# The stage of routed heads, with batches in pairs, head numbers read from SBUF and weights loaded by two queues

### What does this kernel compute?

```python
def _L2_ffn_ref(x, Wq, bq, Wk, bk, Wv, bv, Wr, br, Wo, bo):
    N_HEAD, N_ACTIVE, D_MODEL, D_ATTN = (16, 4, 128, 64)
    B, S, D = x.shape
    H, K, dh = (N_HEAD, N_ACTIVE, D_ATTN)
    dist = jax.nn.softmax(jnp.mean(x @ Wr + br, axis=1), axis=-1)
    top_vals, top_idx = jax.lax.top_k(dist, K)
    sparse = jnp.zeros_like(dist).at[jnp.arange(B)[:, None], top_idx].set(top_vals)
    gates_all = jax.nn.softmax(sparse, axis=1)
    g = jnp.take_along_axis(gates_all, top_idx, axis=1)[:, :, None, None]
    def proj(W, b):
        return (x @ W + b).reshape(B, S, H, dh).transpose(0, 2, 1, 3)
    Q, Kt, V = (proj(Wq, bq), proj(Wk, bk), proj(Wv, bv))
    idx = top_idx[:, :, None, None]
    Qk = jnp.take_along_axis(Q, idx, axis=1) * g
    Kk = jnp.take_along_axis(Kt, idx, axis=1) * g
    Vk = jnp.take_along_axis(V, idx, axis=1) * g
    scores = jnp.einsum('bksd,bktd->bkst', Qk, Kk) / jnp.sqrt(jnp.float32(dh))
    attn = jax.nn.softmax(scores, axis=-1)
    out = jnp.einsum('bkst,bktd->bksd', attn, Vk)
    out = out.transpose(0, 2, 1, 3).reshape(B, S, K * dh)
    return out @ Wo + bo
...
x = x + _L2_ffn_ref(_layernorm(x, axis=-1), ...)
```

### Which lines change?

The stage's main part is rewritten for pairs of batches, without a hardware loop. The head numbers are copied once from DRAM to one SBUF row; SyncE's queue loads heads 0 and 1 of both batches of a pair, GpSimd's queue heads 2 and 3; there are three weight buffers of a pair each. GpSimd gathers the biases of q and k in a tile of its own, so that VectorE adds them with one instruction per batch. TensorE reads x in place, without GpSimd's copy. Scores of even and odd heads lie in two PSUM tiles and are turned in place in them. The router before it is as it was.

Below is the core of the diff; of the removed lines it keeps those on the loads and on the projections and copies of q and k.

```diff
-        w = [st.sb(f"w{j}", [128, R, WC]) for j in range(2)]
+        PAIRS, NW = B // 2, 3
+        SP_HEADS = [(k, r) for k in range(2) for r in range(2)]
+        POOL_HEADS = [(k, r) for k in range(2) for r in range(2, R)]
+        w = [st.sb(f"w{j}", [128, 2, R, WC]) for j in range(NW)]
+        idxs = st.sb("idxs", [1, B * 8], mybir.dt.uint32)
...
+        qk_ps = [st.ps(f"qk{k}", [128, BANK]) for k in range(2)]
+        s_ps = [st.ps(f"s{x}", [128, BANK]) for x in range(2)]
+        v_ps, z_ps, zT_ps, o_ps = (st.ps(n, [128, BANK]) for n in ("v", "z", "zT", "o"))
...
-        def weights_by(b, j):
-
-            return 8 * R * (b - j) + 16 * R
-
-        def batches(eng, body):
-            body(0, 0, True, False)
-            with eng.Fori(0, (B - 2) // 2) as i:
-                body(2 * i + 1, 1, True, True)
-                body(2 * i + 2, 0, True, True)
-            body(B - 1, 1, False, True)
+        def wait_weights(eng, p):
+            eng.wait_ge(w_by_sp[p % NW], 16 * len(SP_HEADS) * (p // NW + 1))
+            if POOL_HEADS:
+                eng.wait_ge(w_by_pool[p % NW], 16 * len(POOL_HEADS) * (p // NW + 1))
+
+        def load(eng, p, heads, landed):
+
+            if p >= NW:
+                eng.wait_ge(v_copied, p - NW + 1)
+            for k, r in heads:
+                at = (2 * p + k) * 8 + r
+                head = eng.value_load(idxs[0:1, at:at + 1], min_val=0, max_val=H - 1)
+                eng.dma_start(w[p % NW][:, k, r, :], I["L2_ffn_heads"][bass.ds(head, 1), :, :].rearrange("a p n -> p (a n)")).then_inc(landed[p % NW], 16)
+
+        def columns(p, k):
+            return slice((2 * p + k) * S, (2 * p + k + 1) * S)
+
+        def half(x):
+            return slice(64 * x, 64 * x + 64)
 
         @block.sync
         def _(sp):
+            sp.dma_start(idxs[:, :], idx_dram.rearrange("b n -> (b n)").unsqueeze(0)).then_inc(idx_in, 16)
             sp.dma_start(wo_sb[:, :, :], I["L2_ffn_Wo"]).then_inc(loaded, 16)
             sp.dma_start(bo_sb[:, :], I["L2_ffn_bo"]).then_inc(loaded, 16)
-
-            def load(b, j):
-                for r in range(R):
-                    head = sp.value_load(idx_dram[bass.ds(b, 1), r:r + 1], min_val=0, max_val=H - 1)
-                    sp.dma_start(w[j][:, r, :], I["L2_ffn_heads"][bass.ds(head, 1), :, :].rearrange("a p n -> p (a n)")).then_inc(w_in[j], 16)
-
-            load(0, 0)
-            load(1, 1)
-
-            def next_load(b, j):
-                sp.wait_ge(v_copied, b - 1)
-                sp.sem_inc(passed, 1)
-                load(b, j)
-
-            with sp.Fori(0, (B - 2) // 2) as i:
-                next_load(2 * i + 2, 0)
-                next_load(2 * i + 3, 1)
+            sp.wait_ge(idx_in, 16)
+            for p in range(PAIRS):
+                load(sp, p, SP_HEADS, w_by_sp)
 
         @block.gpsimd
         def _(pool):
-            def copy_x(b, j):
-                after(pool, v_full, b - 1)
-                nc.gpsimd.tensor_copy(xs[j][:, :], src[:, bass.ds(b * S, S)]).then_inc(xs_ready, 1)
-
-            copy_x(0, 0)
-            copy_x(1, 1)
-            with pool.Fori(0, (B - 2) // 2) as i:
-                copy_x(2 * i + 2, 0)
-                copy_x(2 * i + 3, 1)
+            def gather_bias(p):
+                wait_weights(pool, p)
+                after(pool, qk_copied, 2 * (p - 1))
+                for k in range(2):
+                    for x in range(2):
+                        m = nc.gpsimd.tensor_copy(bias[p % 2][half(x), k, :, :],
+                                                  w[p % NW][half(x), k, x::2, Q0 + d:K0 + d + 1:K0 - Q0].rearrange("p r n -> p n r"))
+                m.then_inc(bias_ready, 1)
+
+            pool.wait_ge(idx_in, 16)
+            for p in range(NW):
+                load(pool, p, POOL_HEADS, w_by_pool)
+            gather_bias(0)
+            for p in range(PAIRS):
+                if p + 1 < PAIRS:
+                    gather_bias(p + 1)
+                if p + NW < PAIRS:
+                    load(pool, p + NW, POOL_HEADS, w_by_pool)
...
-            def project_qk(b, j):
-                pe.wait_ge(w_in[j], weights_by(b, j))
-                after(pe, k_copied, 4 * b)
-                pe.wait_ge(xs_ready, b + 1)
-                for n, c0 in enumerate((Q0, K0)):
-                    for r in range(R):
-                        rows, at = slice(64 * (r % 2), 64 * (r % 2) + 64), (2 * n + r // 2) * S
-                        m = nc.tensor.matmul(qk_ps[rows, at:at + S], w[j][:, r, c0:c0 + d], xs[j][:, :], start=True, stop=True)
-                m.then_inc(qk_full, 1)
-
...
+            def project_qk(p):
+                wait_weights(pe, p)
+                after(pe, qk_copied, 2 * p)
+                for k in range(2):
+                    for n, c0 in enumerate((Q0, K0)):
+                        for r in range(R):
+                            at = (2 * n + r // 2) * S
+                            m = nc.tensor.matmul(qk_ps[k][half(r % 2), at:at + S], w[p % NW][:, k, r, c0:c0 + d], src[:, columns(p, k)],
+                                                 start=True, stop=True)
+                    m.then_inc(qk_full, 1)
+
+            def project_v(p):
+                after(pe, v_copied, p)
+                for k in range(2):
+                    m = nc.tensor.matmul(v_ps[0:S, k * R * d:(k + 1) * R * d], src[:, columns(p, k)], w[p % NW][:, k, :, V0:V0 + d],
                                          start=True, stop=True)
+                m.then_inc(v_full, 1)
+
+            def scores(p):
+                after(pe, prT_ready, 2 * p)
+                for k in range(2):
+                    pe.wait_ge(qk_copied, 2 * p + k + 1)
+                    for r2 in range(2):
+                        for x in range(2):
+                            at = (2 * k + r2) * S
+                            m = nc.tensor.matmul(s_ps[x][0:S, at:at + S], qkT[p % 2][half(x), k, r2, :], qkT[p % 2][half(x), k, 2 + r2, :],
+                                                 start=True, stop=True)
                 m.then_inc(s_full, 1)
 
+            def turn(p, x):
+                pe.wait_ge(exp_done, 8 * p + 4 * x + 4)
+                for n in range(4):
+                    m = nc.tensor.transpose(s_ps[x][0:S, n * S:(n + 1) * S], pr[:, x, n, :], G["ident"][0:S, 0:S])
                 m.then_inc(turned, 1)
 
+            def values(p):
+                pe.wait_ge(v_copied, p + 1)
+                after(pe, z_step, 3 * p)
+                for x in range(2):
+                    pe.wait_ge(prT_ready, 2 * p + x + 1)
+                    for k in range(2):
+                        for r2 in range(2):
+                            at = (k * R + 2 * r2 + x) * d
+                            m = nc.tensor.matmul(z_ps[0:S, at:at + d], prT[:, x, 2 * k + r2, :], v[p % 2][:, k, 2 * r2 + x, :],
+                                                 start=True, stop=True)
                 m.then_inc(z_full, 1)
 
+            def turn_z(p):
+                pe.wait_ge(z_step, 3 * (p + 1))
+                after(pe, zT_ready, p)
+                for k in range(2):
+                    for n in range(2):
+                        m = nc.tensor.transpose(zT_ps[:, (2 * n + k) * S:(2 * n + k + 1) * S], z[:, (2 * k + n) * 128:(2 * k + n + 1) * 128],
+                                                G["ident"][0:S, 0:S])
                 m.then_inc(z_turned, 1)
 
+            def project_out(p):
+                pe.wait_ge(zT_ready, p + 1)
+                after(pe, o_added, p)
+                for n in range(2):
+                    m = nc.tensor.matmul(o_ps[:, 0:2 * S], wo_sb[:, n, :], zT[:, n, :], start=(n == 0), stop=(n == 1))
                 m.then_inc(o_full, 1)
 
+            project_qk(0)
+            project_v(0)
+            for p in range(PAIRS):
+                scores(p)
+                if p >= 1:
+                    turn_z(p - 1)
+                if p + 1 < PAIRS:
+                    project_qk(p + 1)
+                if p >= 1:
+                    project_out(p - 1)
+                turn(p, 0)
+                turn(p, 1)
+                if p + 1 < PAIRS:
+                    project_v(p + 1)
+                values(p)
+            turn_z(PAIRS - 1)
+            project_out(PAIRS - 1)
...
         @block.scalar
         def _(act):
+            def softmax(p, x):
+                act.wait_ge(low_step, 4 * p + 2 * x + 2)
+                after(act, turned, 2 * (p - 1) + x + 1)
+                for k in range(2):
+                    for r2 in range(2):
+                        r, at = 2 * r2 + x, (2 * k + r2) * S
+                        nc.scalar.activation(pr[:, x, 2 * k + r2, :], s_ps[x][0:S, at:at + S], ACT.Exp, bias=low[:, k, r:r + 1],
+                                             scale=g2[0:S, 2 * p + k, r:r + 1], accum_out=tot[:, k, r:r + 1]).then_inc(exp_done, 1)
...
+            for p in range(PAIRS):
+                if p >= 1:
+                    after(act, z_step, 3 * (p - 1) + 1)
+                softmax(p, 0)
```

(165 more changed lines are left out.)

### What did one profiled run look like?

The page is one execution under the profiler, slowest core; times in us unless marked ns, Lnnn a source line. Parts: engine busy times, 40 slices in busy tenths (PEclk is TensorE's granted clock), DMA queues, the critical chain, the costliest instruction groups (busy, mean ns, idle before and its releaser), DMA issues. The chain is left out here.

```text
span 7879.7 us, 190136 instructions
## 1 busy us (share of the span) xinstructions
PE 6686.8 (85%) x74861; PEld 4111.4 (52%) x74861; DVE 4501.1 (57%) x10642; ACT 3936.3 (50%) x9411; POOL 1381.5 (18%) x922
## 2 busy tenths in 40 slices
PE   7979999997989799999988987787669866777787
PEld 4535555664446366666654445454445534555542
DVE  5758888873456577777753335534437634555531
ACT  4745666662146466666643336542227624555531
POOL 1221111110012234334410002200002202112100
PEclk9988999998999899999989997798559977889886
DMA  0015555540000355555510000052110006666600
GB/s 23 1 58 163 159 153 152 165 130 20 0 11 1 90 156 153 146 157 158 155 43 27 0 6 0 0 183 77 45 41 2 1 30 202 177 177 183 181 27 12
DMA packets 287037, 682.90 MB, mean 87 GB/s; under 512 B 113657, under 2 KB 153078, under 8 KB 279374
## 3 DMA queue, kind: packets, MB, share of 16 engines
q1 hardware_dynamic: 286286, 672.33, 29.6%
HBM read 413.78 MB, written 242.88 MB: 83 GB/s over the span
## 5 line engine op out<-in xcount | busy, mean ns | idle before, releaser
L974 DVE CUSTOM_DVE_ANT_0 s4x_junk<-s4x_ps_ring,s4x_maskb 100x482 f32<-100x482 f32 (+1 forms) x1536 | 929.1, 656 | 332.3 <-PE s4x_ps_ring L705 314.8
L977 DVE TENSOR_REDUCE s1x_seg_max<-s1x_ps_ring 100x1 f32<-100x482 f32 (+1 forms) x1536 | 915.0, 651 | 236.9 <-PE s1x_ps_ring L705 212.6
L896 ACT ACTIVATE s4x_p<-s4x_ps_sc 128x800 f32<-128x800 f32 x768 | 637.0, 837 | 230.3 <-PE s4x_ps_sc L758 229.1
L977 DVE TENSOR_REDUCE s10x_seg_max<-s10x_ps_ring 100x1 f32<-100x482 f32 (+1 forms) x768 | 467.1, 653 | 475.1 <-PE s10x_ps_ring L705 465.6
L896 ACT ACTIVATE s1x_p<-s1x_ps_sc 128x800 f32<-128x800 f32 x768 | 629.7, 836 | 142.4 <-PE s1x_ps_sc L758 137.0
L705 PE MATMUL s1x_ps_ring<-s1x_kst,s1x_qmax 48*100 48x482 bf16 (+1 forms) x1536 | 444.8, 408 | 96.3 <-DVE s1x_seg_max L977 74.7
L705 PE MATMUL s4x_ps_ring<-s4x_kst,s4x_qmax 48*100 48x482 bf16 (+1 forms) x1536 | 412.7, 400 | 33.3 <-DMA s4x_kst<-k_parts 15.9
L371 DVE TENSOR_TENSOR s5f_hid<-s5f_acted,s5f_ps_wt 128x400 f32<-128x400 f32 x288 | 163.9, 571 | 329.4 <-ACT s5f_acted L348 217.9
L776 PE MATMUL s1x_ps_zps<-s1x_p,s1x_v 128*32 128x100 f32 x12288 | 348.7, 254 | 1.7 <-issue 1.6
L776 PE MATMUL s4x_ps_zps<-s4x_p,s4x_v 128*32 128x100 f32 x12288 | 344.5, 252 | 2.0 <-issue 2.0
L758 PE MATMUL s1x_ps_sc<-s1x_qst,s1x_kst 51*128 51x100 bf16 x6144 | 336.2, 207 | 1.6 <-ACT s1x_p L896 1.3
(11 more groups left out here) (668 smaller groups left out, 14750.9 us busy)
## 6 DMA issues: line engine op xcount, KB each, us to landing
k_parts<-s1x_k SPq DMA_DIRECT2D x192, 384.0 KB, 4.9
s1x_kst<-k_parts SPq DMA_DIRECT2D x256, 288.0 KB, 4.9
k_parts<-s4x_k SPq DMA_DIRECT2D x192, 384.0 KB, 5.3
s4x_kst<-k_parts SPq DMA_DIRECT2D x256, 288.0 KB, 5.0
k_parts<-s10x_k SPq DMA_DIRECT2D x192, 384.0 KB, 4.1
s10x_kst<-k_parts SPq DMA_DIRECT2D x64, 1152.0 KB, 7.4
s7xa_ctx<-in_ctx SPq DMA_DIRECT2D x32, 768.0 KB, 4.3
s1x_ctx<-in_ctxT SPq DMA_DIRECT2D x32, 722.0 KB, 5.0
```

The lines of the kernel that those rows point to most:

```text
L896: nc.scalar.activation(p[g % NP][:, :, :], sc[g % 2][:, :, 0:4 * S], ACT.Exp, scale=scale).then_inc(exp_done, 1)
L974: nc.vector.tensor_tensor_reduce(junk[((3 * pair + sg) * X + x) % 2][:, 0:w], bank[0:S, 0:w], maskb[bj][:, at:at + w], 1.0, -3.0e38, ALU.a ...
L977: nc.vector.tensor_reduce(top, bank[0:S, 0:w], AX.X, ALU.max).then_inc(ring_dve, 1)
```

### How long did it take before?

| | us |
|---|---|
| median of 3 runs | 7869.26 |
| lowest, highest | 7866.73, 7894.56 |
| profiled execution | 7881.51 |
| its span in the trace | 7879.7 |
| stage of routed heads after the router, in the trace | about 5480 to 5856 |

### What happened to the run time?

Change in run time: -2.9%.

| | before | after |
|---|---|---|
| median, us | 7871.10 (7866.73 to 7894.56, 4 runs) | 7648.59 (7638.00 to 7653.88, 4 runs) |
| ratio to before, 95% interval | 1 | 0.971 (0.9688 to 0.9732) |
| profiled execution, its span | 7881.51, 7879.7 | 7653.88, 7652.2 |

The kernel is 222.5 us faster. The two spans differ by 227.5 us, and nearly all of it lies in the changed stage: from the first load of head weights to the last add to x it took 5480.75 to about 5862.4 us before, 381.7 us, and takes 5482.12 to 5639.9 us now, 157.8 us.

What follows compares the result with a forecast made beforehand. Weight loads bound the routed heads (376 us); afterwards a pair's chain would. 16 x 10.5 us plus 20 us is 188 us, so 7869 - 188 = 7681 us, put at 7690 for clock waver; range 7640 to 7770 us.

Steps and rivals of the forecast that it cites:

- a chain inside each pair: Routed heads, at full clock: dependent steps from scores to values bind each pair, together 10.3 us, above 7.2 us of matmuls.
- the handovers inside a pair: Routed heads: passing work between the steps of a pair's chain was put at 1.5 us, as a term of its own.
- The sum: Routed heads: 16 pairs of 10.5 us plus 20 us of fill and drain, 188 us in place of 376.
- the eight exponentials with the copy of z: Chain of a pair: eight exponentials of about 0.42 us, 3.4 us, and the copy of z, 0.5 us.
- the odd heads' transposes and their copy: Chain of a pair: transposes and their copy were put at 1.3 us.
- the waver of the clock: TensorE's clock may waver in the routed heads, so the kernel's 7681 us was raised to 7690.
- The stage's end before: End of the routed heads in the kernel before, whose 32 batches were taken as some 376 us.
- four loads at 1.2 us: Weight loads of the routed heads: four per queue and pair were put at 4.7 us, off the path.
- the exponential of 0.42 us: Chain of a pair: each of eight exponentials was put at about 0.42 us, 3.4 us in all.
- The rival: GpSimd's queue issues weight loads slowly, 6 us each: 24 us a pair, kernel 7897 us; chance of slower 0.03.
- the density alone: TensorE in the routed heads: dense packing should lift the clock to full, as in a stage 85.40% busy at 1.00.

Runs made afterwards that it cites:

- the kernel with one queue: The kernel after with all eight weight loads of a pair on SyncE's queue, unrolled, GpSimd only gathering biases; 7662.73 us, ratio 0.9733.

### Why was the prediction right, and where its terms were off?

**The forecast, 7690 us in a range of 7640 to 7770, held the measured 7648.6 us, near its lower end; the direction and the mechanism were right.** It said that the stage of routed heads was paced by the loads of its weights, that two unrolled queues would take them off the path, that TensorE, packed more densely, would get its full clock, and that a chain inside each pair would then set the pace. All are seen: TensorE's wait for weights fell from 126.4 to 10.9 us, the granted clock rose from 0.50 to 0.99, and a pair of batches takes 8.67 us where two batches took 23.2 (5486.7 to 5846.0 us for 31 batches before).

**The main cause is two limits in a row.** The first is the pace of the loads: in its hardware loop SyncE issued one every 2.93 us on average, four per batch, 11.7 us where a batch took 11.6. With these loads unrolled and nothing else changed the kernel took 7778.3 us, 95 us of the 222; with the loop kept and the head numbers read from SBUF it took 7781.9 us. With everything of the change but the loads, which went back into a loop on one queue reading DRAM, it took 7842.2 us, 31 us better than before, and about that much is accounted for by the loads that lie outside the loop in that form (an estimate: 24 more loads than before, at 1.3 us in place of 2.9). So without faster loads the rest of the change brings little or nothing of its own, and with them it brings some 129 us more. It is not a sum of parts: the second limit came into sight only once the first was gone.

**The second limit is the chain of one batch, run mostly at half clock.** With the whole stage unrolled but still one batch at a time, the kernel took 7766.6 us, a batch 8.35 us, and the granted clock was 0.57, mostly 1.2 GHz, with TensorE busy 81% of the time. Matmuls without a reader, put in TensorE's waits, raised the clock to 1.00 and gave 7709.1 us. The change itself, 7648.6 us, is 60 us below that at the same clock. In steps, each kernel against the kernel before measured beside it: 95 us by the pace of the loads, 4 by unrolling the other engines (not clear of noise), 61 by the clock, 62 by the pairs with their wider instructions, three buffers and second queue. In the traces the stage, from its first load to its last add, goes from 381.7 us to 291.7, 280.9, 223.3 and 157.8, which makes the steps 90, 11, 58 and 66. Of the last step the second queue has 7 us by the traces and 12 to 14 by the medians; pairing, wide instructions and buffers were not separated further. With the added matmuls TensorE waited for weights again, 15.0 us in all of which 9.9 before the first batch, so some 5 us of that step may be the buffers' and the queue's.

What the pairs do at full clock is seen in the timeline of the kernel after (start, us, what, idle before):

```profile
5566.00 0.95 PE L1967 MATMUL s8a_ps_s<-s8a_qkT 64*100 64x100 f32 x16
...
5567.40 1.59 PE L1949 MATMUL s8a_ps_qk<-xn,s8a_w 128*64 128x100 f32 x32
...
5567.86 0.43 ACT L2031 ACTIVATE s8a_pr<-s8a_ps_s,s8a_low,s8a_g 100x100 f32<-100x100 f32 x1 [3.49 <-DVE s8a_low L2082]
...
5569.52 0.51 ACT L2037 ACTIVATE s8a_zT<-s8a_ps_zT 128x400 f32<-128x400 f32 x1
...
5570.08 0.94 PE L2002 MATMUL s8a_ps_o<-s8a_zT,s8a_wo 128*128 128x200 f32 x4 [1.08 <-ACT s8a_zT L2037]
...
5570.86 0.51 PE L1974 MATMUL s8a_ps_s<-ident,s8a_pr 100*100 100x100 f32 x4
...
5571.55 0.54 ACT L2042 ACTIVATE s8a_prT<-s8a_ps_s 100x400 f32<-100x400 f32 x1
5571.75 0.55 PE L1974 MATMUL s8a_ps_s<-ident,s8a_pr 100*100 100x100 f32 x4 [0.38 <-ACT s8a_pr L2031]
...
5572.34 0.51 ACT L2042 ACTIVATE s8a_prT<-s8a_ps_s 100x400 f32<-100x400 f32 x1 [0.24 <-PE s8a_ps_s L1974]
...
5573.00 1.54 PE L1985 MATMUL s8a_ps_z<-s8a_v,s8a_prT 100*100 100x64 f32 x16
...
5574.48 0.95 PE L1967 MATMUL s8a_ps_s<-s8a_qkT 64*100 64x100 f32 x16
```

From the scores to the first exponential pass 1.86 us, the eight exponentials and the copy of z take until 5571.55, and the next pair's scores start at 5574.48, 8.48 us after these. The way through maxima, handovers and transposes is walked once for two batches. VectorE's work per batch fell from 4.74 us (151.61 us busy in the stage, / 32) to 2.30 (73.73 us busy over 5482 to 5640 us, / 32).

**The term that was mis-sized is the handovers inside a pair.** The sum took 10.5 us a pair: 10.3 from its terms, and 0.2 more without a reason. Read from start to start, the scores take 1.0 us (forecast 1.0), the maxima 0.9 (1.0), the eight exponentials with the copy of z 3.7 (3.9), the odd heads' transposes and their copy 1.25 (5571.75 to 5573.00; 1.3), and the values 1.5 (1.6). These readings hold the handovers between the steps already, and only 0.2 us stand outside them, where the sum put 1.5 on top: that is 1.3 of the 2.0 us by which this pair stays under 10.5. The even heads' transposes cost nothing, since they run while ScalarE is still at the odd heads' exponentials. 16 x (10.5 - 8.67) is 29 us of the 41 between forecast and result. Another 9 us are the waver of the clock, put on top of the sum of 7681; it didn't come, 0.99 was granted. The stage's end before was also read 6 us too early, 5856 in place of 5862 us, which the forecast gain lacked. The three together are 44 us, a little more than the 41. Two slips changed nothing: four loads at 1.2 us are 4.8 us and not 4.7, and the exponential of 0.42 us has a mean of 430 ns in its row.

**What else it said.** That reading the numbers and addresses in the loop was slow, not the transfer, was right, but the cause is narrower than told: read from SBUF in the loop, a load issues every 1.17 us; read from DRAM without the loop, every 1.27 us; only a DRAM read at the loop's address is slow, 2.93 us on average. The rival, a GpSimd queue that needs 6 us a load, didn't come: it issues every 1.16 us. The forecast gave the clock to the density alone, and that was too simple: without pairs TensorE was busy 81% and the clock stayed at 0.57, while after the change it is busy 83% at 0.99. The clock did rise with a denser TensorE, as forecast, but the busy share that the forecast read it from doesn't tell these two cases apart, so that step was right in part by luck. The busy share in the profile is of time, not of work: with the added matmuls and the full clock, a batch's own matmuls fill about 60% of its 6.57 us (an estimate: 92% busy, 147.45 / 160, less the (46.9 + 19.0) / 31 = 2.1 us a batch of the added ones), where at 0.57 they filled 81%. What TensorE has to have done for the clock to rise is not settled by these runs.

The Trainium skill, "TensorE: Matmul & The Clock Gate", section "What's actually happening", says that the clock is throttled by default and that a monitor releases it by how busy the engine has lately been. The run with matmuls that nobody reads agrees: 0.57 without them, 1.00 with them. The Trainium skill, "DMA: Bandwidth & Descriptors", section "SWDGE vs HWDGE vs iDMA", says that GpSimd's transfers have their descriptors computed in software and SyncE's in hardware, which sets up faster. The trace agrees weakly: 3.1 us against 2.8 from issue to landing, with about the same interval between issues. Both queues' loads landed later than the 2.1 us of the kernel with one queue, so sharing may be part of it.

### What carries over to other kernels?

When a wait for a transfer ends last, look at how often the transfers are issued before blaming their size: here they landed 2.0 us after issue, and the 2.9 us between issues was the limit, of which either of two small edits (numbers read from SBUF, or no loop around the DRAM read) takes off more than half. After such a limit falls, look at the granted clock of the stage: here a chain of short steps left TensorE near half clock (0.57) though it looked 81% busy, and working on two batches at once filled the waits and went with a clock of 0.99. Undo each half of a change alone before crediting either: these two gave 95 and 31 us apart, and 222 together.

### What was not expected of the hardware?

- A register load of a head number from DRAM at an address from the loop's register, with the DMA issued on it, took 2.7 to 3.5 us per load, though the same read costs 1.27 us unrolled, and the same loop 1.17 us with the number in SBUF.
- The clock went to its full level and stayed there when matmuls without any use were added, and the kernel became 57.5 us faster by doing more.
- The loads of GpSimd appear in a queue of their own kind, with fewer and larger packets: half the weights in 3072 packets and 8.46 MB, where before all of them were part of 18646 packets and 16.97 MB.

```profile
q1 hardware_dynamic: 10432, 10.74, 14.4%
q0 software_dynamic: 3072, 8.46, 13.7%
```

These two rows are the DMA queues of the kernel after, 5460 to 5700 us (packets, MB, share of 16 engines). Per byte the software queue's packets took more of the engines' time, not less: 13.7% for 8.46 MB against 14.4% for 10.74 MB.
